# VectorE scales q directly behind k, up weights are fetched earlier, and the clamp takes a tensor

### What is the reference?

```python
q, k, v = split(shift_tokens(x) @ Wqkv[i])            # 3 x 1024 columns
q = l2norm(q) * q_scale[i]; k = l2norm(k) * k_scale[i] # t / max(norm(t), 1e-12), by head
q = q*cos*scale + rotate_half(q)*sin*scale
k = k*cos*inv + rotate_half(k)*sin*inv
x = local_attention(q, k, v) @ Wo[i] + x               # softmax over 64 keys
xn = layernorm(shift_tokens(x)) * g + b
a, gate = split(xn @ W1[i] + b1[i])
x = (a * gelu(gate)) @ W2[i] + b2[i] + x
```

### What was edited?

VectorE scales q directly after k in each slot, and no longer after the maxima, the subtraction, the sums of squares and the clamp. The clamp becomes a tensor_tensor with a constant tensor. The fetch of the next layer's up weights (W1) is issued in the slot of the last gated product; the product that folds the bias, and the addition that reads it, stand two slots later.

```diff
@@ tensor
                 if s == 0:
+                    mean(g - 2)
+                if s == 2:
                     fold_bias(g - 2)
-                    mean(g - 2)
@@ vector
+            dve.memset(norm_min[:, :], NORM_MIN ** 2)
...
-                dve.tensor_scalar(ssm[:, u % 2, :], ss[:, :], NORM_MIN ** 2, None, ALU.max).then_inc(ssm_done, 1)
+                dve.tensor_tensor(ssm[:, u % 2, :], ss[:, :], norm_min[:, :], ALU.max).then_inc(ssm_done, 1)
...
                 scale_k(n - 2)
+                scale_q(n - 2)
                 maxima(n - 4)
                 invert_sum(n - 5)
                 less_maxima(n - 4)
                 if s == 1:
-                    add_bias(g - 2)
                     centre(g - 2)
                 if s == 2:
                     add_eps(g - 2)
+                if s == 3:
+                    add_bias(g - 2)
...
                 if s == 7:
                     add_attention(g - 1, 1)
-                scale_q(n - 2)
                 scale_o(n - 5)
@@ sync
-            def next_ffn(g):
+            def next_up(g):
                 if not 0 <= g < GROUPS - B or g % B != B - 1:
                     return
-                layer = g // B + 1
                 sp.wait_ge(*evicted("a1", g))
-                sp.dma_start(w1[:, 0:2 * DFF], W1[layer]).then_inc(w1_dma, 16)
+                sp.dma_start(w1[:, 0:2 * DFF], W1[g // B + 1]).then_inc(w1_dma, 16)
+
+            def next_down(g):
+                if not 0 <= g < GROUPS - B or g % B != B - 1:
+                    return
                 sp.wait_ge(*evicted("down", g))
-                second_weights(layer)
+                second_weights(g // B + 1)
...
+                if s == 6:
+                    next_up(g - 2)
                 if s == 0:
-                    next_ffn(g - 3)
+                    next_down(g - 3)
```

More of the change, by code:

```diff
@@ L114, in build @@
         shift_back = sb("shift_back", [P, 1])
+        norm_min = sb("norm_min", [P, 2 * HU])
         qT = sb("qT", [P, 2, HP, P])
```

### What does the profiler show before the change?

The page is one execution under the profiler, slowest core; times in us unless marked ns, Lnnn a source line. Parts: engine busy times, 40 slices in busy tenths (PEclk is TensorE's granted clock), DMA queues, the critical chain, the costliest instruction groups (busy, mean ns, idle before and its releaser), DMA issues.

```text
span 2391.5 us, 48609 instructions
## 1 busy us (share of the span) xinstructions
PE 1890.1 (79%) x18100; PEld 1165.2 (49%) x18100; DVE 1382.1 (58%) x2779; ACT 1311.1 (55%) x2363; POOL 1483.4 (62%) x1200
## 2 busy tenths in 40 slices
PE   6678888788787788788788778888878888777887
PEld 4345554445454444454445444545544454444554
DVE  3555665655565655556656555566655665646564
ACT  2355655655456556455565555565645655646553
POOL 2577676666566666566666656666656676656660
PEclk7699999989899999999999989999989999989998
DMA  3022222222222222222212121222221221111221
GB/s 82 18 55 60 53 52 51 47 54 52 54 47 52 51 52 52 51 52 55 46 44 66 45 55 45 52 48 56 54 56 43 52 53 42 45 46 44 45 50 36
DMA packets 154989, 120.46 MB, mean 50 GB/s; under 512 B 42577, under 2 KB 151173, under 8 KB 154629
## 3 DMA queue, kind: packets, MB, share of 16 engines
q1 hardware_dynamic: 154757, 117.35, 21.0%
HBM read 18.66 MB, written 1.05 MB: 8 GB/s over the span
## 4 chain that ended last, share of the span: by engine, by line
PE 70%; DVE 22%; issue 5%; SPq 1%; DMA 1%; ACT 0%; POOL 0%; DVEq 0%; ACTq 0%; POOLq 0%
PE qk_bank L366 18%; PE ring_bank L436 9%; PE ring_bank L377 7%; PE ring_bank L460 7%; PE sc_bank L411 7%; PE ring_bank L504 5%; DVE qkn L841 5%; DVE ss L807 5%; PE ring_bank L424 4%; PE ring_bank L449 3%; PE ring_bank L398 3%; PE ring_bank L515 3%; DVE uT L939 2%; DVE o L881 1%; PE ring_bank L495 1%
## 5 line engine op out<-in xcount | busy, mean ns | idle before, releaser
L1029 POOL TENSOR_TENSOR turned<-qkn,tables 128x512 f32<-128x512 f32 x384 | 488.2, 1271 | 759.3 <-DVE qkn L833 447.3
L366 PE MATMUL qk_bank<-wqkv,xT 128*128 128x512 f32 x768 | 442.2, 705 | 381.6 <-DVE qkn L841 381.6
L617 ACT ACTIVATE vs<-ring_bank 128x512 f32<-128x512 f32 x192 | 114.6, 597 | 793.2 <-PE ring_bank L377 793.2
L881 DVE TENSOR_TENSOR o<-ring_bank,rr 128x512 f32<-128x512 f32 x192 | 132.8, 692 | 687.3 <-PE ring_bank L436 687.3
L1036 POOL TENSOR_TENSOR turned<-qkn,tables 128x512 f32<-128x512 f32 x384 | 488.6, 1272 | 0.0
L366 PEld LDWEIGHTS qk_bank<-wqkv,xT 128*128 128x128 f32 x768 | 147.1, 213 | 535.1 <-DVE qkn L841 374.4
L644 ACT ACTIVATE kB<-ring_bank 64x512 f32<-64x512 f32 x384 | 225.2, 586 | 74.8 <-PE ring_bank L398 72.5
L1072 POOL TENSOR_TENSOR turned<-turned 128x512 f32<-128x512 f32 x192 | 243.6, 1269 | 15.1
L1065 POOL TENSOR_TENSOR turned<-turned 128x512 f32<-128x512 f32 x192 | 243.2, 1267 | 15.1
L436 PEld LDWEIGHTS ring_bank<-vw,pT 128*32 128x32 f32 x6144 | 164.4, 114 | 171.9 <-issue 170.3
L377 PE MATMUL ring_bank<-wqkv,xT 128*128 128x512 f32 x384 | 217.6, 648 | 36.1 <-DVE uT L939 34.6
(11 more groups left out here) (155 smaller groups left out, 2907.2 us busy)
## 6 DMA issues: line engine op xcount, KB each, us to landing
vw<-vs SPq DMA_DIRECT2D x1152, 64.0 KB, 2.1
vw<-vs SPq DMA_DIRECT2D x672, 32.0 KB, 1.9
wqkv<-in_L_ffn_Wqkv_dram SPq DMA_DIRECT2D x20, 384.0 KB, 3.5
wo<-in_L_ffn_Wo_dram SPq DMA_DIRECT2D x20, 128.0 KB, 3.2
w<-in_L_ffn_W_dram SPq DMA_DIRECT2D x6, 341.0 KB, 3.4
wqkv<-in_L_ffn_Wqkv_dram SPq DMA_DIRECT2D x1, 1536.0 KB, 10.6
x<-in_x_dram SPq DMA_DIRECT2D x2, 512.0 KB, 4.2
out_dram<-x SPq DMA_DIRECT2D x4, 256.0 KB, 2.5
```

Of the source, the lines that this page charges most:

```text
L366: mm = pe.matmul(QK[u % 2][:, i * UW:(i + 1) * UW], tok, wqkv[:, layer % 2, cut:cut + UW], start=True, stop=True)
L1029: return pool.tensor_tensor(heads(turned[:, u % 2, 2 * i, :]), heads(qkn[:, u % 2, i * UW:(i + 1) * UW]), table.unsqueeze(1).to_broadcast( ...
```

### How long did it take before?

| | before |
|---|---|
| time, median of 3 | 2389.36 us (2389.02 to 2389.78) |
| the profiled execution's own time / its span | 2393.62 us / 2391.5 us |
| busy: TensorE, VectorE, ScalarE, GpSimd | 1890.1, 1382.1, 1311.1, 1483.4 us |
| mean granted TensorE clock | 0.942 of full speed |
| chain that ended last, by engine | PE 70%, DVE 22%, issue 5% |
| chain, largest lines | PE L366 (q and k products) 18%, PE L436 9%, DVE L841 (scale q) 5%, DVE L807 (sums of squares) 5% |
| L366 matmuls, 768 of them | 442.2 us busy, mean 705 ns |
| GpSimd, each of six operations a unit | mean 1267 to 1272 ns |
| clamp L813, 192 of them | 174 ns least, 175 median, 1103 most |

### Faster or slower?

Change in run time: -21.4%.

The changed kernel took 1879.81 us (median of 4 runs, 1879.26 to 1880.17), the kernel before 2389.57 us on the same chip. The ratio is 0.7862 with a 95% interval of 0.7848 to 0.7875: a fifth of the time is gone.

A forecast was written before the change was run, and what follows sets the result against it. TensorE, stopped by a closed loop with VectorE's scaling of q, was taken to bound the kernel: 2389 - 382 - 35 = 1972 us, plus 100 for new waits, less 60 for the clock, 2012; predicted 2010 us, 1930 to 2120.

The forecast's parts named there:

- The wait for q goes away, 382 us: TensorE's q and k products waiting for VectorE to scale q of two units before: 381.6 us in 169 waits removed.
- the release comes 3.9 us earlier: VectorE's scaling of q: the change moves the release about 3.9 us earlier, more than TensorE's idle 2.6 us.
- The early fetch of the up weights takes away 35.1 us of waits: TensorE's waits for the up weights: fetching them earlier takes away 35.1 us.
- About 0.5 us a slot, 100 us, comes back as new waits on GpSimd, ScalarE and the ring: All slots: new waits on GpSimd, ScalarE and the ring give back about 0.5 us a slot, 100 us.
- About 60 us comes back from the clock: TensorE's q and k products: with fewer pauses, about 60 us of 160 us won back by running nearer full clock.
- The 160 us: Four q and k products: 1.99 us at full clock against 2.82 us in the mean (4 x 705 ns), in all.
- The new form of the clamp is worth a few microseconds at most: VectorE's clamp: the new form wins a few microseconds at most, as its median is 175 ns.
- The way to end slower: Maxima and subtraction 0.69 us later in 192 slots: 130 us lost, less 35, 2485 us; slower by over 0.2% 0.04.

### Why the prediction had the right side and too small a size

The main cause of the 510 us is one wait. TensorE's q and k products write a PSUM buffer that VectorE must first empty by scaling q, and VectorE did that last in its slot, behind the maxima, the subtraction, the sums of squares and the clamp. VectorE's slot in turn ended on the scaling of the attention output, which waits for a product that stands behind those q and k products (687.3 us of VectorE's idle time before, 122.5 after). So the two engines went round in a closed loop: 10.4 us in a slot without a projection, in which TensorE had 7.6 us of work, and 92.9 us over a group of eight slots, with 75.0 us of work. With q scaled directly behind k TensorE's wait for the scaled q fell from 381.6 to 6.4 us. With that move alone the kernel took 0.8068 of the time before, which is 90% of the measured gain ((1 - 0.8068) / (1 - 0.7862)).

**The wait for q goes away, 382 us.** Right: 375 us of it went. The reason given was right too, that the release comes 3.9 us earlier, which is more than the idle 2.6 us. In the slot that was read, VectorE began to scale q 4.64 us behind k; now it is 0.61 us in the median, 4.0 us earlier. Most slots gained more, as the median distance before was 5.42 us. With q put behind the maxima and the subtraction, 1.39 us later than in the changed kernel, the span was 50.6 us longer and not 267, since longer slots hid the delay.

**The early fetch of the up weights takes away 35.1 us of waits.** Right in its wait, which is gone. Its worth depends on the rest: with q scaled late, as before, the profiled span lost 33.6 us by it, with q scaled early 47.6 us.

**About 0.5 us a slot, 100 us, comes back as new waits on GpSimd, ScalarE and the ring.** This step failed, and it is the larger part of the miss. Apart from the waits for q and for the up weights, TensorE was idle for 84.7 us before (501.4 - 381.6 - 35.1) and for 101.7 us after (108.1 - 6.4): 17 us came back. The forecast saw that GpSimd's 7.6 us a unit come close to TensorE's work only in slots without a projection, yet it charged half a microsecond to all 192. GpSimd works from buffers two units deep, and five slots in eight take over 9 us, so it catches up. In a group of eight slots it is busy for 61.7 of 72.4 us, it still stood idle for 218 us of the run waiting for the scaled k, and TensorE waited for it 11.3 us in the whole run. That the buffers do it is argued from these numbers; no run changed them.

**About 60 us comes back from the clock.** Mis-sized: TensorE's busy time fell by 119.8 us, and not all of that is the clock. The 160 us of which the 60 were to be a part were also worked out wrongly. Four times the mean of 705 ns is not what four products take, since one's end overlaps the next one's start; the line's busy time over its units is, 442.2 / 192 = 2.30 us, and it became 367.8 / 192 = 1.92 us, 74 us in all. Against the 1.99 us at full clock only 0.31 us a unit were to be had, 60 us; that the forecast named this number, as a share of 160, is luck. The attention products gave 9.9 us, the fold of the bias 6.6 and the mean 5.2. The remaining 24 us are spread over other lines and over overlaps between them and were not told apart. That some products ran at the lower clock before can be read from the windows of the kernel before; the third column from the end is the granted clock:

```profile
1215.00:1218.40 3.40, 3.40 (x4) 1.16 (x4) 0.00 (x0) 0.14 (x1) 3.24 (x3) 0.55 0.00 0
...
1250.60:1252.50 1.90, 1.88 (x4) 0.68 (x4) 0.00 (x0) 0.00 (x0) 1.79 (x2) 1.00 0.01 2
```

The four products took 3.49 us near half clock, behind an idle 2.68 us, and 1.99 us at the full clock, behind an idle 2.60 us. Granted clocks of 0.51 (1238.5 to 1242.0) and 1.00 are the two levels, 1.2 and 2.4 GHz. A pause did not always bring the low clock, but with the pauses gone it became rare: 0.942 of full speed in the mean before, 0.980 after. The Trainium skill, TensorE: Matmul & The Clock Gate, Part 1, lists two states, an idle one at 1.2 GHz and a busy one at 2.4 GHz; the two levels of the windows agree. What the clock gave back can be bounded: by these means the low level held for about 277 us of the span before (2 x 0.058 x 2391.5) and 75 us after, and had TensorE been busy all through the difference, the full clock would have saved half of it, 101 us. The rest, 19 us or more, is an estimate of what came without the clock: four products took 1.99 us behind a pause and 1.88 us behind other products, both at full clock.

**The new form of the clamp is worth a few microseconds at most.** Right for the time: with the old clamp put back, the ratio was 0.7841 (0.7821 to 0.7862) against 0.7862 (0.7848 to 0.7875). The operation itself did not stay at its median of 175 ns, which is told below.

**The way to end slower, that the maxima and the subtraction come 0.69 us later in each slot and the loop through mask, exponentials and scores then sets it.** It did not happen: no wait of the score products stands among TensorE's longest.

The sum in spans: 2391.5 - 375.2 (q) - 35.1 (weights) - 119.8 (busy time) + 17.0 (other idle) = 1878.4 us. The forecast had 100 for the 17 and 60 for the 119.8, 143 us too high in these two terms. The rest of the sum was 9 us too low.

That the cause is the PSUM release, and not that q reaches GpSimd earlier, was tested: when GpSimd was made to wait with q until it started 5.30 us behind k in the median (5.42 before, 3.81 in the changed kernel), the kernel took 1938 us in its one run, and 89% of the gain stayed. TensorE's busy time was 1783.5 us with the move of q alone and 1884.1 us with the early fetch alone, so of the 119.8 us the move accounts for 106.6.

### What carries over to other kernels?

When the busiest engine waits in every slot for one small release, follow that release round until it comes back to the same engine. If it does, the loop's length sets the slot, and moving the release in front of work that nobody on the loop waits for wins up to the difference between the loop and the engine's own work. Compare other engines with the mean slot over a whole group and not with the shortest one, as long as buffers let them run behind. Take a line's time from its busy total over its number of units, not from the mean of one product times their number, when the products overlap.

### What did the runs show of the hardware?

Many of VectorE's operations between SBUF tiles became longer though they do the same work. Lengths of some lines in the kernel before (duration ns least/median/most):

```profile
L820 DVE SCALAR_TENSOR_TENSOR step<-seed x192: 161/167/808, 93.6 to 2326.4; 128x16 f32<-128x16 f32 x192
...
L923 DVE SCALAR_TENSOR_TENSOR rstd<-dsq,rstd x24: 691/691/693, 268.6 to 2373.0; 128x512 f32<-128x512 f32 x24
...
L807 DVE TENSOR_REDUCE ss<-sq x192: 1204/1209/1220, 91.5 to 2320.7; 128x16 f32<-128x1024 f32 x192
```

The same three in the changed kernel:

```profile
L823 DVE SCALAR_TENSOR_TENSOR step<-seed x192: 155/672/1210, 92.5 to 1812.8; 128x16 f32<-128x16 f32 x192
...
L926 DVE SCALAR_TENSOR_TENSOR rstd<-dsq,rstd x24: 692/1643/1652, 236.7 to 1859.8; 128x512 f32<-128x512 f32 x24
...
L810 DVE TENSOR_REDUCE ss<-sq x192: 1204/1209/1220, 90.5 to 1808.2; 128x16 f32<-128x1024 f32 x192
```

These two operations with two SBUF inputs went from 167 to 672 ns and from 691 to 1643 in the median, while a reduction with one SBUF input kept its 1209 ns to the nanosecond, and scaling k, which reads PSUM, its 692 ns. The timeline of the changed kernel shows what they wait for:

```profile
955.98 1.28 POOL L1040 TENSOR_TENSOR turned<-qkn,tables 128x512 f32<-128x512 f32 x1
...
956.13 1.16 DVE L826 TENSOR_TENSOR step<-step,ssm 128x16 f32<-128x16 f32 x1
```

A VectorE operation of 0.17 us took 1.16 us and ended at 957.29, as GpSimd's operation ended at 957.26. It isn't so each time: this operation kept its median of 175 ns and reached 1282. But the end is always the same. Between 135 and 1800 us of the changed kernel 29 of 184 of this operation and 128 of 184 clamps took over 0.3 us, and every one of them ended within 0.06 us of the end of an operation of GpSimd. In the kernel before, GpSimd stood idle for 447 us waiting for the scaled k, which comes right behind these operations. The Trainium skill, SBUF — State Buffer, Who interferes with whom, says that a VectorE instruction with two SBUF inputs contends with a GpSimd instruction that reads SBUF; the trace agrees. The same section says that tensor_scalar can contend too, when it enters a two-port mode. In which mode the clamp ran the trace doesn't show, but its lengths are in keeping with that: a mean of 653 ns as tensor_scalar and 654 ns as tensor_tensor. GpSimd's own operations grew far less, by 0.3 to 4.4% in the mean (the most is 1267 to 1323 ns, for the sum of q). This made VectorE busy for 229 us more (1382.1 to 1610.7) and cost little here, since TensorE set the pace: its longest remaining wait for VectorE, 34.6 us, is the same as before. On a kernel bound by VectorE it should count, which no run here shows.
